# Beginning of an attention and expert kernel: query weights loaded first, their mean from sums of pairs, output weights split later, variances on ScalarE

## Chip, cores and metric

One core of a Trainium2 chip runs the kernel. The metric is the device time of one execution in microseconds (us). The engines are named as in the profile: PE (TensorE), DVE (VectorE), ACT (ScalarE), POOL (GpSimd), SP (the queue of SyncE).

## What is computed

A batch of 8 x 512 tokens of width 512 passes a cross attention (16 query heads, 2 key and value heads of width 32, rotary positions, a key mask) and then a feed-forward layer with 8 experts, two per token, and one shared expert. What the change touches is the first layer norm and the three projections:

```python
m = jnp.mean(x, axis=-1, keepdims=True); v = jnp.var(x, axis=-1, keepdims=True)
xn = (x - m) / jnp.sqrt(v + 1e-5)
Q = rope(xn @ wq); K = rope(ctx @ wk); V = ctx @ wv      # wq 512x512, wk and wv 512x64
x = x + softmax(where(mask == 0, -1e9, Q @ K.T / sqrt(32))) @ V @ wo
```

## The kernel before

The attention runs batch by batch (B = 8), each in TT = 4 tiles of 128 tokens and DC = 4 chunks of 128 features. The layer norm is folded into the query projection. The mean over features is taken out of the weights instead of out of x: `mean_of_weights` (L690) multiplies the four quarters of wq with a constant matrix of 1/512 and so has the mean over all 512 rows in one PSUM bank, and VectorE subtracts it from every quarter (L1013). The standard deviation is applied to the projected queries: `projected_q` (L928) turns them by the rotary tables and scales by rstd.

Products that need more than one pass are split: a value is rounded to a high part (an ACT copy or POOL cast to fp32r) and a low part (the difference), and `product` (L730) makes three matmuls of them. So wq (L624 high, L1016 low), x transposed (L555 high, `x_low` L895 low) and wo (`split_wo` L494) are all split. x comes in twice, as rows (`x_in`, for the statistics) and transposed (`xT_in`, for the projection).

There is one stream of instructions per engine, in an order written out by hand. Each engine runs a part named "start", which prepares the queries, keys and values of batch 0, then "first", four-fold loops over batches ("middle"), "last" and "end". The change touches the "start" alone. Its order before, engine by engine:

- SP loads ident and pick (constants), the four quarters of wq, then per tile xT and ctx for tiles 0 and 1, x rows for tiles 0 and 1, and for tiles 2 and 3 ctx, xT and x rows, each after its slot is free (L329, L337, L341). The x rows of tile t + 2 wait for the statistics of tile t. Then come the mask, wo, two pieces of expert weights and copies of turned queries (L361).
- ACT issues the loads of wk, wv and two rotary tables, then rounds xT 0, the four centred quarters, xT 1, 2 and 3, and copies turned keys.
- DVE casts the constants (L1007 to L1009), makes the low part of xT 0, centres the four quarters, makes their four low parts, then the low part of xT 1 and the statistics of tile 0 (`stats_of` L879, `moments_of` L884). Per tile it then turns k and copies v (`projected_kv` L919), takes the statistics of the next tile, turns q (L928) and makes the low part of the tile after the next. It adds the last tile's two rotary parts itself (L1030).
- POOL makes rstd by a power (`inverse_root` L456), finishes k (`finish_k` L467) and adds the two rotary parts of q of tiles 0 to 2 (`finish_q` L485). With the part "first" it begins to split wo, which `split_wo` does in two operations of 128x2048.
- PE waits for the constants, makes the mean, and then per tile the k and v product (L698), the q product (L736) and the turning of the keys before (L705). With all four tiles of q added it turns them (L712) and makes the first scores.

The tile `q_sin` has no second buffer: a tile's q is turned only when the addition of the tile before is done. wo is loaded into the half of q that batch 0 doesn't use.

## Time and profile before

| what | value |
|---|---|
| median of three runs | 1428.33 us (1426.19 to 1428.5) |
| the profiled execution | 1431.77 us |
| its span, first to last instruction | 1429.7 us |
| mean granted clock of PE | 0.992 |
| busy in the span: PE, DVE, ACT, POOL | 96%, 67%, 59%, 41% |

A busy share is the time in which an engine had an instruction running, as part of the span; PE's ends are modelled. The chain of waits follows the work that ended last back from the end of the kernel, so what stands on it decides when the kernel ends. In rows of a timeline the first number is the start in us from the span's start, the second the duration in us, then the engine, the line of the kernel, the operation, the tiles written and read and their shapes; in brackets stands the idle time of the engine before the instruction and what ended it.

### The profile page before, as it was taken

The numbers are of one execution on the slowest core, as the hardware profiler recorded it, in microseconds if no ns is written. First come the engines' busy times: TensorE is split into PE (matmuls) and PEld (weight loads), VectorE is DVE, ScalarE is ACT, GpSimd is POOL, SyncE is SP. The second block draws the span as 40 slices with busy tenths as digits, with TensorE's granted clock in tenths as the row PEclk, the third lists the DMA queues.
The fourth block names the chain that finished last, engine by engine and source line by source line (L and its number), as shares of the span: only waits on it lengthen the run. The fifth ranks groups of instructions, "written<-read, shape, count | busy, mean of one in ns | idle before, by whom it ended". The sixth has DMA issues, their size and how long they took to land.

```text
span 1429.7 us, 28293 instructions
## 1 busy us (share of the span) xinstructions
PE 1375.3 (96%) x8114; PEld 1068.1 (75%) x8114; DVE 962.9 (67%) x2653; ACT 845.2 (59%) x1951; POOL 580.4 (41%) x718
## 2 busy tenths in 40 slices
PE   6798999999999999999899999999999999999997
PEld 4575777777777777777576777877778888888885
DVE  5888889889898898988776666666653433334342
ACT  2688979889798897988983222222213444434342
POOL 3342433424334243343154333333334555555553
PEclk9799999999999999999999999999999999999999
DMA  5545455465554645545366232222257779785652
GB/s 202 144 122 154 135 173 156 137 194 138 174 157 137 196 131 177 159 135 156 102 197 220 64 108 82 80 82 82 76 142 204 200 174 280 183 198 103 112 77 37
DMA packets 146069, 206.62 MB, mean 145 GB/s; under 512 B 35455, under 2 KB 73087, under 8 KB 145922
## 3 DMA queue, kind: packets, MB, share of 16 engines
q1 hardware_dynamic: 124850, 167.44, 38.5%
q0 software_dynamic: 17952, 33.64, 12.9%
q10 hardware_dynamic: 3120, 3.74, 0.8%
q8 instruction: 73, 1.20, 0.4%
q14 instruction: 74, 0.61, 0.2%
HBM read 105.49 MB, written 69.35 MB: 122 GB/s over the span
## 4 chain that ended last, share of the span: by engine, by line
PE 81%; DVE 5%; ACT 5%; issue 3%; POOL 2%; DMA 2%; SPq 1%; another core or an unknown queue 0%; DVEq 0%; POOLq 0%; ACTq 0%
PE psum L1480 13%; PE psum L1482 13%; PE psum L1481 12%; PE psum L687 12%; PE psum L802 7%; PE psum L781 6%; PE psum L732 3%; PE psum L733 3%; PE psum L734 3%; ACT a_probs L585 3%; PE psum L1547 2%; ACT a_probsT L591 2%; PE psum L702 1%; DVE a_probs L947 1%; PE psum L1576 1%
## 5 line engine op out<-in xcount | busy, mean ns | idle before, releaser
L585 ACT ACTIVATE a_probs<-a_probs,a_low 128x512 f32<-128x512 f32 x512 | 366.7, 717 | 84.5 <-DVE a_low L947 82.9
L947 DVE CUSTOM_DVE_ANT_0 a_probs<-psum,a_bias 128x512 f32<-128x512 f32 x512 | 345.5, 686 | 75.6 <-PE psum L781 72.2
L687 PE MATMUL psum<-a_ident,a_probs 128*128 128x128 f32 x2048 | 311.0, 275 | 8.0 <-ACT a_probsT L591 5.8
L687 PEld LDWEIGHTS psum<-a_ident,a_probs 128*128 128x128 f32 x2048 | 245.3, 141 | 77.3 <-issue 27.2
L781 PE MATMUL psum<-a_kT,a_q_stack 128*128 128x512 f32 x512 | 247.2, 484 | 10.2 <-DVE a_low L947 5.4
L591 ACT ACTIVATE a_probsT<-psum 128x512 f32<-128x512 f32 x328 | 190.7, 582 | 10.0 <-PE psum L687 9.8
L1349 POOL DMA_INDIRECT out<-b_y,b_pairs_sb x71 | 112.7, 1587 | 149.8 <-DMA out<-b_y,b_pairs_sb 84.5
L1781 DVE SCALAR_TENSOR_TENSOR b_v_hidden<-b_v_hidden,psum 128x256 f32<-128x256 f32 x71 | 29.9, 421 | 164.6 <-ACT b_v_hidden L1445 97.1
L953 DVE COPY a_probsT<-psum 128x512 f32<-128x512 f32 x184 | 126.0, 685 | 6.0 <-PE psum L687 4.1
L1480 PE MATMUL psum<-b_w,b_vT_hi 128*128 x284 | 117.3, 413 | 0.0
L802 PE MATMUL psum<-a_probsT,a_v 128*32 128x512 f32 x1024 | 116.7, 595 | 0.0
L781 PEld LDWEIGHTS psum<-a_kT,a_q_stack 128*128 128x128 f32 x512 | 97.9, 191 | 19.1 <-issue 9.8
L1482 PE MATMUL psum<-b_w,b_vT_lo 128*128 x284 | 111.5, 393 | 0.0
L507 POOL CAST a_w_hi<-a_w_raw 128x256 fp32r<-128x256 f32 x96 | 38.5, 401 | 178.1 <-DMA w_halves<-a_w_lo 109.2
L1481 PE MATMUL psum<-b_w,b_vT_hi 128*128 x284 | 110.7, 390 | 0.0
L1445 ACT ACTIVATE b_v_hidden<-psum 128x256 f32<-128x256 f32 x71 | 27.3, 385 | 130.8 <-PE psum L1482 127.2
L585 ACT ACTIVATION_READ_ACCUMULATOR a_probs<-a_probs,a_low 128x1 f32 x512 | 97.4, 190 | 0.0
L1333 POOL DMA_INDIRECT b_rows<-xn_rows,b_pairs_sb x71 | 74.0, 1042 | 34.1 <-issue 32.3
L1257 POOL DMA_INDIRECT pairs<-b_pair,b_slot x64 | 67.9, 1060 | 34.9 <-DVE b_token L1736 18.7
L1247 POOL TENSOR_TENSOR b_rstd<-b_moments,a_half 128x1 f32<-128x1 f32 x32 | 19.4, 606 | 154.1 <-DVE b_moments L1656 154.0
L802 PEld LDWEIGHTS psum<-a_probsT,a_v 128*32 128x32 f32 x1024 | 29.9, 109 | 63.6 <-issue 61.6
L1389 ACT ACTIVATE b_act_half<-psum 128x512 f32<-128x512 f32 x32 | 19.1, 598 | 96.9 <-PE psum L1482 94.2
(217 smaller groups left out, 3059.1 us busy)
## 6 DMA issues: line engine op xcount, KB each, us to landing
b_w<-w_halves SPq DMA_DIRECT2D x16, 1536.0 KB
a_q_stack<-a_qT_hi SPq DMA_DIRECT2D x254, 64.0 KB, 2.0
a_q_stack<-a_qT_lo SPq DMA_DIRECT2D x253, 64.0 KB, 2.0
w_halves<-a_w_hi SPq DMA_DIRECT2D x96, 128.0 KB, 2.0
w_halves<-a_w_lo SPq DMA_DIRECT2D x96, 128.0 KB, 2.0
a_xT_in<-in_x_turned SPq DMA_DIRECT2D x32, 256.0 KB, 3.0
a_ctx_in<-in_ctx SPq DMA_DIRECT2D x32, 256.0 KB, 3.0
a_x_in<-in_x SPq DMA_DIRECT2D x32, 256.0 KB, 3.3
```

The costliest lines, as they stand in the source:

```text
L585: nc.scalar.activation(probs[:, h % 2, t], probs[:, h % 2, t], ACT.Exp, bias=low[:, h % H, t:t + 1], scale=-1.0, accum_out=total[:, h // G ...
L591: nc.scalar.activation(probsT[:, ring(h, t)], psum[:, t_bank(h, t)], ACT.Copy).then_inc(s["t_freed_act"], 1)
L687: last = nc.tensor.transpose(out[:, P * i:P * (i + 1)], src(i), identity[:])
L781: nc.tensor.matmul(psum[:, t % 2], q_stack[:, stack_slot(h), P * t:P * (t + 1)], kT[:, batch, at // REP], start=True, stop=True).then_inc( ...
L802: last = nc.tensor.matmul(psum[DK * j:DK * (j + 1), OUT, P * t:P * (t + tiles)], v[:, batch, c, DK * (h // REP):DK * (h // REP + 1)], turn ...
L947: nc.vector.tensor_tensor_reduce(probs[:, h % 2, t], psum[:, t % 2], bias[:, t], 1.0, HUGE, ALU.add, ALU.min, low[:, h % H, t:t + 1]).then ...
L953: nc.vector.tensor_copy(probsT[:, ring(h, t)], psum[:, t_bank(h, t)]).then_inc(s["t_freed_vec"], 1)
L1333: pool.indirect_dma_start(out=rows[:, n % X_SLOTS], out_offset=None, in_=xn_all, in_offset=bass.IndirectOffsetOnAxis(ap=pairs_sb[:, n, 0:1 ...
L1349: pool.indirect_dma_start(out=out_all, out_offset=bass.IndirectOffsetOnAxis(ap=pairs_sb[:, n, 0:1], axis=0), in_=y[:, n % Y_SLOTS], in_off ...
L1480: nc.tensor.matmul(out, lh, rh, start=start, stop=False)
L1481: nc.tensor.matmul(out, lh, rl, start=False, stop=False)
L1482: return nc.tensor.matmul(out, ll, rh, start=False, stop=stop)
```

## The change

SP now issues two quarters of wq first, ACT the other two ahead of its own loads; ident and pick follow xT 0 and ctx 0. VectorE adds the quarters in pairs, and the mean takes two matmuls over the sums; PE's wait for the constants moves behind the mean. Centring and low parts of the quarters alternate, two quarters apart. In the "start" the sum and the centred sum of squares of each x tile come from ScalarE (a Copy scaled by -1/512 and a Square with that as bias, both with an accumulator), and GpSimd divides the second by 512 and adds epsilon; VectorE's statistics go out of the "start". GpSimd splits wo only after the four q tiles are added, quarter by quarter.

```diff
--- before.py
+++ after.py
@@ -180,7 +180,7 @@
     RING = (2, 3, 4, TURN)
 
     names = "const_in kv_in ident_in wo_in mask_in wq_rounded wo_rounded wo_split weights_split consts_ready half_ready bias_ready "
-    names += "stats_ready aggregated moments_ready rstd_ready mean_filled wq_centred xT_rounded "
+    names += "stats_ready aggregated moments_ready rstd_ready wq_added mean_filled wq_centred xT_rounded "
     names += "xT_split q_filled q_rotated kv_filled kv_read kT_filled kT_ready "
     names += "qT_filled qT_rounded qT_split inverse_filled inverseT_ready spread_filled spread_ready wo_filled x2_ready "
     names += "q_added k_added k_rounded k_split k_ready "
@@ -387,13 +387,14 @@
 
         def body(part, b, par, more=True):
             if part == "start":
+                for c in range(2):
+                    sp.dma_start(probs[:, 0, c], wq[P * c:P * (c + 1)]).then_inc(wq_in[0], 16)
+                load_xT(b, 0)
+                load_ctx(b, 0)
                 for dst, src in ((ident, k["ident"]), (pick_raw, k["pick"])):
                     sp.dma_start(dst[:], src).then_inc(s["ident_in"], 16)
-                for c in range(DC):
-                    sp.dma_start(probs[:, 0, c], wq[P * c:P * (c + 1)]).then_inc(wq_in[c // 2], 16)
-                for t in range(2):
-                    load_xT(b, t)
-                    load_ctx(b, t)
+                load_xT(b, 1)
+                load_ctx(b, 1)
                 for t in range(2):
                     load_x_rows(b, t)
                 for t in range(2, TT):
@@ -453,6 +454,12 @@
         body("last", B - 1, 1, False)
         body("end", B, 0, False)
     def on_gpsimd(pool, following):
+        def moments_of(b, t):
+            pool.wait_ge(s["stats_ready"], upto(b, "xT", t))
+            alone(pool, s["passed"])
+            wait_count(pool, s["rstd_ready"], upto(b, "xT", t - 1))
+            nc.gpsimd.tensor_scalar(moments[:, 1:2], stats[:, TT + t % 2:TT + t % 2 + 1], 1.0 / D, EPS, ALU.mult, ALU.add).then_inc(s["moments_ready"], 1)
+
         def inverse_root(b, t):
 
             pool.wait_ge(s["moments_ready"], upto(b, "xT", t))
@@ -494,9 +501,14 @@
         def split_wo(par):
             pool.wait_ge(s["wo_in"], 16)
             alone(pool, s["passed"])
-            nc.gpsimd.tensor_copy(wo_hi[:], q[:, 1 - par]).then_inc(s["wo_rounded"], 1)
+            pool.wait_ge(s["q_added"], TT)
+            for c in range(DC):
+                last = nc.gpsimd.tensor_copy(wo_hi[:, c], q[:, 1 - par, c])
+            last.then_inc(s["wo_rounded"], 1)
             pool.wait_ge(s["wo_rounded"], 1)
-            nc.gpsimd.tensor_tensor(wo_lo[:], q[:, 1 - par], wo_hi[:].bitcast(F32), ALU.subtract).then_inc(s["wo_split"], 1)
+            for c in range(DC):
+                last = nc.gpsimd.tensor_tensor(wo_lo[:, c], q[:, 1 - par, c], wo_hi[:, c].bitcast(F32), ALU.subtract)
+            last.then_inc(s["wo_split"], 1)
 
         def split_piece(b, n):
             pool.wait_ge(w_in[n % 2], b * (8 * PIECES) + 16 * (n // 2 + 1))
@@ -513,10 +525,12 @@
                 nc.gpsimd.memset(ones[:], 1.0 / D).then_inc(s["half_ready"], 1)
                 nc.gpsimd.memset(half[:], -0.5).then_inc(s["half_ready"], 1)
                 pool.wait_ge(s["half_ready"], 2)
+                moments_of(b, 0)
                 inverse_root(b, 0)
                 for t in range(TT):
                     finish_k(b, t)
                     if t + 1 < TT:
+                        moments_of(b, t + 1)
                         inverse_root(b, t + 1)
                         finish_q(b, par, t)
                 return
@@ -554,6 +568,14 @@
             wait_count(act, s["q_filled"], upto(b, "q", t - (2 if part == "start" else 1)))
             nc.scalar.activation(turned_x_in(part, t)[0], xT_in[:, t % 2], ACT.Copy).then_inc(s["xT_rounded"], 1)
 
+        def squares_of(b, t):
+            n = upto(b, "xT", t)
+            act.wait_ge(x_loaded[t % 2], b * 32 + (48 + 16 * (t // 2)))
+            nc.scalar.activation(spread[:], x_in[:, t % 2], ACT.Copy, scale=-1.0 / D, accum_out=stats[:, t:t + 1]).then_inc(s["aggregated"], 1)
+            act.wait_ge(s["aggregated"], n)
+            wait_count(act, s["moments_ready"], n - 2)
+            nc.scalar.activation(att[:], x_in[:, t % 2], ACT.Square, bias=stats[:, t:t + 1], scale=1.0, accum_out=stats[:, TT + t % 2:TT + t % 2 + 1]).then_inc(s["stats_ready"], 1)
+
         def turned_q(part, b, i):
             act.wait_ge(s["qT_filled"], upto(b, "qT", i))
             for j in range(GH):
@@ -614,6 +636,8 @@
 
         def body(part, b, par):
             if part == "start":
+                for c in range(2, DC):
+                    act.dma_start(probs[:, 0, c], wq[P * c:P * (c + 1)]).then_inc(wq_in[1], 16)
                 act.dma_start(wkv[:, :, 0:KV], wk.rearrange("(c p) n -> p c n", p=P)).then_inc(s["kv_in"], 16)
                 act.dma_start(wkv[:, :, KV:2 * KV], wv.rearrange("(c p) n -> p c n", p=P)).then_inc(s["kv_in"], 16)
                 for dst, src in ((rope_k, k["rope_k"]), (rope_q, k["rope_q"])):
@@ -624,6 +648,9 @@
                     nc.scalar.activation(wq_hi[:, c], probs[:, 0, c], ACT.Copy).then_inc(s["wq_rounded"], 1)
                 for t in range(1, TT):
                     turned_x(part, b, t)
+                    if t == 1:
+                        squares_of(b, 0)
+                    squares_of(b, t)
                     if t >= 2:
                         turned_k(part, b, par, t - 2)
                 turned_k(part, b, par, TT - 2)
@@ -658,8 +685,6 @@
         bodies(act, body)
 
     def on_tensor(pe, following):
-        pe.wait_ge(s["ident_in"], 32)
-        pe.wait_ge(s["consts_ready"], 3)
 
         def wait_emptied(b, kind, i, back):
 
@@ -690,9 +715,9 @@
         def mean_of_weights():
 
             pe.wait_ge(s["half_ready"], 2)
-            for c in range(DC):
-                pe.wait_ge(wq_in[c // 2], 32)
-                last = nc.tensor.matmul(psum[:, 1], ones[:], probs[:, 0, c], start=(c == 0), stop=(c == DC - 1))
+            for r in range(2):
+                pe.wait_ge(s["wq_added"], r + 1)
+                last = nc.tensor.matmul(psum[:, 1], ones[:], probs[:, 1, r], start=(r == 0), stop=(r == 1))
             last.then_inc(s["mean_filled"], 1)
 
         def project_kv(part, b, t):
@@ -828,6 +853,8 @@
         def body(part, b, par):
             if part == "start":
                 mean_of_weights()
+                pe.wait_ge(s["ident_in"], 32)
+                pe.wait_ge(s["consts_ready"], 3)
                 pe.wait_ge(s["kv_in"], 32)
                 for t in range(TT):
                     project_kv(part, b, t)
@@ -1003,26 +1030,27 @@
 
         def body(part, b, par):
             if part == "start":
+                for r in range(2):
+                    dve.wait_ge(wq_in[r], 32)
+                    nc.vector.tensor_tensor(probs[:, 1, r], probs[:, 0, 2 * r], probs[:, 0, 2 * r + 1], ALU.add).then_inc(s["wq_added"], 1)
                 dve.wait_ge(s["ident_in"], 32)
                 nc.vector.tensor_copy(ident_r[:], ident[:]).then_inc(s["consts_ready"], 1)
                 nc.vector.tensor_copy(pick[:], pick_raw[:]).then_inc(s["consts_ready"], 1)
                 nc.vector.tensor_scalar(inverseT[:].rearrange("p (t n) -> p t n", t=TT), ident[:].unsqueeze(1).broadcast_to([P, TT, P]), 0.0, None, ALU.mult).then_inc(s["consts_ready"], 1)
                 x_low(part, b, 0)
                 dve.wait_ge(s["mean_filled"], 1)
-                for c in range(DC):
-                    nc.vector.tensor_tensor(probs[:, 0, c], probs[:, 0, c], psum[:, 1], ALU.subtract).then_inc(s["wq_centred"], 1)
-                for c in range(DC):
+                for c in range(DC + 2):
+                    if c < DC:
+                        nc.vector.tensor_tensor(probs[:, 0, c], probs[:, 0, c], psum[:, 1], ALU.subtract).then_inc(s["wq_centred"], 1)
+                    if c < 2:
+                        continue
+                    c -= 2
                     dve.wait_ge(s["wq_rounded"], c + 1)
                     nc.vector.tensor_tensor(wq_lo[:, c], probs[:, 0, c], wq_hi[:, c].bitcast(F32), ALU.subtract).then_inc(s["weights_split"], 1)
                 x_low(part, b, 1)
-                stats_of(b, 0)
-                moments_of(b, 0)
                 dve.wait_ge(s["const_in"], 32)
                 for t in range(TT):
                     projected_kv(part, b, par, t)
-                    if t + 1 < TT:
-                        stats_of(b, t + 1)
-                        moments_of(b, t + 1)
                     projected_q(part, b, par, t)
                     if t + 2 < TT:
                         x_low(part, b, t + 2)
```

## Rows read from the trace of the kernel before

**Rows 1.** Chain of waits, first 75 us; columns: start us, us, what.

```profile
2.37 5.69 DMA a_probs<-in_L_xattn_wq
8.20 6.69 PE psum L695 x8
14.91 2.48 DVE a_probs L1013 x4
17.39 2.41 DVE a_wq_lo L1016 x4
...
40.96 2.00 DMA a_q_stack<-a_qT_lo
```

**Rows 2.** DMA issues at 3.81, 15.80 and 23.86: count, KB, us to landing.

```profile
a_xT_in<-in_x_turned SPq DMA_DIRECT2D x1, 256.0 KB, 6.3
...
a_ctx_in<-in_ctx SPq DMA_DIRECT2D x1, 256.0 KB, 2.6
...
a_q<-in_L_xattn_wo SPq DMA_DIRECT2D x1, 1024.0 KB, 9.1
```

**Rows 3.** Stretches of 2 us; last three columns: PE clock, DMA share, GB/s.

```profile
2.00:4.00 2.00, 0.00 (x0) 0.00 (x0) 0.00 (x0) 1.18 (x1) 0.00 (x0) 1.00 0.94 219
4.00:6.00 2.00, 0.00 (x0) 0.00 (x0) 0.70 (x3) 0.10 (x1) 0.00 (x0) 1.00 0.96 256
6.00:8.00 2.00, 0.00 (x0) 0.00 (x0) 0.00 (x0) 0.00 (x0) 0.00 (x0) 1.00 1.03 378
8.00:10.00 2.00, 1.80 (x2) 0.84 (x3) 0.00 (x0) 0.00 (x0) 0.00 (x0) 1.00 1.04 402
```

**Rows 4.** Timeline, PE's weight loads at the end of the mean.

```profile
13.45 0.34 PEld L695 LDWEIGHTS psum<-a_probs,a_ones 128*128 128x128 f32 x1 [0.52 <-issue]
14.28 0.19 PEld L702 LDWEIGHTS psum<-a_wkv,a_ctx_in 128*128 128x128 f32 x1 [0.50 <-issue]
```

**Rows 5.** Timeline, the table load of ScalarE and operations of VectorE.

```profile
2.82 1.28 ACT L555 ACT_TABLE_LOAD   x1 [2.82 <-issue]
...
20.32 0.69 DVE L882 BATCH_NORM_STATS2 a_stats<-a_x_in 128x6 f32<-128x512 f32 x1
...
21.56 0.23 DVE L906 TENSOR_TENSOR a_k_cos<-psum,a_rope_k 128x64 f32<-128x64 f32 x1
...
28.52 0.68 DVE L898 TENSOR_TENSOR a_attT_lo<-a_xT_in,a_attT_hi 128x512 fp32r<-128x512 f32 x1
...
35.39 2.36 DVE L1030 TENSOR_TENSOR a_q<-a_q,a_q_sin 128x512 f32<-128x512 f32 x1
...
40.28 2.92 DVE L1033 TENSOR_SCALAR a_bias<-a_probsT 128x2048 f32<-128x2048 int32 x1
```

**Rows 6.** The page's costliest groups: count, busy us, mean ns, idle before.

```profile
L585 ACT ACTIVATE a_probs<-a_probs,a_low 128x512 f32<-128x512 f32 x512 | 366.7, 717 | 84.5 <-DVE a_low L947 82.9
...
L585 ACT ACTIVATION_READ_ACCUMULATOR a_probs<-a_probs,a_low 128x1 f32 x512 | 97.4, 190 | 0.0
```

**Rows 7.** Timeline, operations of GpSimd.

```profile
0.87 0.10 POOL L514 MEMSET a_half<- 128x1 f32 x1
...
23.02 0.24 POOL L478 CAST a_k_stack<-a_k_rot 128x64 fp32r<-128x64 f32 x1 [0.25 <-POOL a_k_rot L471]
...
24.91 1.66 POOL L487 TENSOR_TENSOR a_q<-a_q,a_q_sin 128x512 f32<-128x512 f32 x1 [0.27 <-DVE a_q_sin L907]
...
28.16 0.55 POOL L461 TENSOR_TENSOR a_rstd<-a_moments,a_half 128x1 f32<-128x1 f32 x1
...
32.47 1.26 POOL L487 TENSOR_TENSOR a_q<-a_q,a_q_sin 128x512 f32<-128x512 f32 x1
...
35.31 1.90 POOL L497 CAST a_wo_hi<-a_q 128x2048 fp32r<-128x2048 f32 x1
```

**Rows 8.** Stretches of 2 us behind the start; the clock is third from the end.

```profile
34.00:36.00 2.00, 0.00 (x0) 0.00 (x0) 1.97 (x4) 0.00 (x0) 1.49 (x5) 0.68 0.00 0
...
50.00:52.00 2.00, 2.00 (x11) 1.82 (x10) 1.70 (x4) 1.11 (x3) 0.00 (x0) 0.55 0.89 279
```

## Prediction, made before the changed kernel was run

> **What bounds the kernel now.** I read the page's busy shares first: PE is busy for 96% of the span, so after the beginning nothing but PE's work, or a wait that holds it up, makes time. Then the chain of waits over the first 75 us, because the change touches only that stretch. It shows a beginning with hardly any PE work that is itself a chain [rows 1]: the second quarter of the query weights lands at 8.06, eight matmul records for the column mean run to 14.9, VectorE centres and splits four quarters until 19.8, then the chain alternates between VectorE and GpSimd [rows 7], and VectorE's last q addition, 2.36 from 35.39, ends at 37.75 [rows 5]. I call 37.75 T (the four query tiles are added, PE may turn them) and 14.91 C (VectorE begins to centre). What follows T is a fixed sequence (transposes, splits, a stack copy that lands at 42.96, scores), and after that PE is loaded. A shift of T should therefore arrive whole at the end.
>
> The next view was the DMA issues with their landing times [rows 2] and the traffic in 2 us stretches [rows 3]. While the ACT queue moves wk, wv and rope tables the engines carry 219 and 256 GB/s; with only the 2 KB rows of the SP queue, 378 and 402.
>
> The timeline gave the rest [rows 4, 5]. **The mean runs slowly**: 8 records in 6.69 us are 0.84 each and their weight loads take 0.34, while the first load of the next product at 14.28 takes 0.19. The granted clock reads 1.00 in both places, but durations say that PE was at its lower level (1.2 GHz) until about 14.2 and at 2.4 GHz after it. **VectorE's last q addition takes 2.36**, where a two-input operation of the same shape takes 0.68: it was issued just as GpSimd's cast of wo (1.90, from 35.31) began, and ended 0.54 after that cast [rows 5, 7].
>
> **The change part by part.**
>
> *Weights first.* Four quarters of 262 KB, 1,049 KB in all, now lead both queues. Bytes begin to move at 2.0 [rows 3]. At 378 to 402 GB/s they take 2.6 to 2.8 us, to about 4.7. Landing comes later than the bytes: xT of tile 0, issued at 3.81, lands 6.3 later at 10.1 [rows 2]; 1,966 KB lie up to its end (ident and pick 131, wq 1,049, ACT's four 524, itself 262), and the three stretches from 2.0 to 8.0 moved 1,706 and the next 804 per 2 us, so its bytes were through at 8.65, a lag of 1.45. A quarter alone takes 2.6 from issue [rows 2]; 0.87 + 2.6 + three more of 0.65 gives 5.4. I take 5.9 (between 5.4 and 6.2) for both pairs, against 8.06.
>
> *Mean from sums.* Two additions of 0.68 on VectorE are new (the low part at 28.52 has this shape [rows 5]); the first is on the path, the second lies beside PE's first product. PE starts at 5.9 + 0.7 = 6.6 and does four records instead of eight: 4 x 0.84 = 3.35, so the mean is there at 10.0 against 14.9.
>
> *The identity goes behind.* VectorE now meets its wait for ident and pick after the additions, and behind that wait stand the two casts, the zeroing of inverseT and the low part of xT 0: 0.7 and 0.6 us, then the centring. The SP queue has xT 0 and ctx 0 ahead of ident and pick: 655 KB from 4.7 on, with the ACT queue's 524 KB beside them. Lower bound, SP alone at 390 GB/s: 4.7 + 1.7 + 1.45 = 7.8. Upper bound, the same mix as now: 655 KB of SP and 524 KB of ACT took from 2.0 to 8.06 [rows 1, 3], 6.1 us, so 10.8. I take 9.6, nearer the upper end since the slow rows of wk and wv lie in it. Casts and low part, 1.3, bring C to 10.9; by the lower end C is the mean's 10.1, by the upper 12.1. So C comes 4.0 us earlier (2.8 to 4.8). The matmuls of k and v 0 wait for the same constants; PE has nothing else then, at no cost.
>
> *Centring and splitting interleaved.* The same eight operations, 4.9 us in all, but the first split quarter is ready at C + 2.5 instead of C + 3.1. PE's first query tile is paced by the fourth: no change at its end, C + 5.8.
>
> *Variances to ScalarE.* VectorE loses per tile 0.69 of statistics, the aggregate and the addition of epsilon: 20.32 to 21.56, 1.24 [rows 5]; four times 5.0 us. ScalarE gains a Copy and a Square with accumulators: by the Exp rows 0.72 and 0.19 each [rows 6], some 1.9 per tile with the wait between them, 7.6 in all. ScalarE is idle for most of this stretch. Queued behind the first two tiles' squares on it is xT 2, begun at C + 8.4 instead of C + 6.3; its low part is due on VectorE after q 0 is turned, at about C + 9.1, so it is just covered. If that cover is missing, PE's third tile is up to 1 us later, and has 1.5 of slack against GpSimd. SP's load of x rows 2 waits for the first squares (C + 6.4; now C + 6.1), and the last x rows, mask and wo queued behind it go out up to 2 us later relative to C; wo, which takes 9.1 to land [rows 2], is there by 29 against T of 33. No cost. Whether Square needs another table load is not shown; one would cost the 1.28 of the load at 2.82 [rows 5], beside other work.
>
> *GpSimd gets the moment.* From C + 7.5 to T, GpSimd is the bound: k, root and q addition repeat every 3.8 us (two periods from 24.91 to 32.47) [rows 7]. Each of three further tiles gains a 128x1 operation and a wait for it. Bounds for the operation: 0.10 (a fill of 128x1) and 0.55 (the power of 128x1), nearest the cast of 128x64 at 0.24; the wait 0.25 [rows 7]. I take 0.45 a tile, 1.35 in all; bounds 1.05 and 2.4. The two q additions that took 1.66 instead of 1.26 had waited for VectorE's low part beside them [rows 7]; VectorE now does that part earlier, beside the moment or root. I count neither gain nor loss, and 0.8 either way as bound. A small operation need not be held up so: the root from 28.16 to 28.71 kept its 0.55 and the low part from 28.52 its 0.68 [rows 5, 7]. The GPSIMD Engine Reference of the Trainium skill (section Specifications) says that GpSimd's SBUF interfaces are shared with VectorE, with contention for VectorE instructions that have two SBUF inputs. By that rule each low part would hold up the moment or the root it meets; that is one rival below, and here the row speaks against it for an overlap of 0.19 only.
>
> *wo split later.* The split waits for T, so the last q addition takes 0.68: 1.68 back. GpSimd is then busy with wo until about T + 9, and its next work, a root of the following batch, comes much later. VectorE's bias (2.92 from 40.28 beside the split [rows 5]) has to get in between pieces of at most 1.3, and is due only at the first scores, T + 6.2. No cost.
>
> From C to T: 22.85 now, less 0.1 (q 0 turned a little sooner), plus 1.35, less 1.68: about 22.4, a gain of 0.4 (from 1.4 lost to 1.5 gained).
>
> **Sum.** 4.0 + 0.4 = 4.4 us, bounds 1.4 and 6.3. The profiled execution took 1431.77, of it 1429.7 span and 2.07 around it; it would take 1427.4. The median of the three runs is 1428.33, 3.4 below that execution; the same 4.4 off it gives 1423.9.
>
> **The rivals.**
>
> *The identity is late.* C is 12.1: gain 2.8 + 0.4 = 3.2, 1425.1. For it: the mix was that slow. Against it: SP's rows ahead of ident are long ones now. 20%.
>
> *GpSimd eats it.* The moment costs 0.8 a tile and VectorE's low parts of tiles 2 and 3 hold up the small operations, 0.4 each time: T is C + 24.3, 1.4 lost, gain 2.6, 1425.7. For it: GpSimd is the bound from C + 7.5, and the change adds work there only. 12%.
>
> *The clock stays low (the slower side).* The mean gives PE half its earlier run of work, and the granted clock can also rise late: after T it falls to 0.50 at 34:36 and is back only in 50:52 [rows 8], though scores start at 43. At the lower level a tile of k, v and q takes 8 us instead of 4, against GpSimd's 4.3. Slack takes 1.5 of it. If the first two tiles run low, PE's second tile ends 5.8 late and T about 3 late: gain 1.4, 1426.9. If three do, it is 4 more: 1431, slower. It decides from the point at which the low level lasts into the third tile. Against it: the level rose behind work that began at 8.2, and again behind work that began at 43, with gaps; here work begins at 6.6 and has one short gap before the projection. The page TensorE: Matmul & The Clock Gate of the Trainium skill (section What's actually happening) says that the throttled state is the default and activity releases it; the slow mean agrees, and by it less work ahead of the projection means a later release. 8%.
>
> *No difference that shows*: a gain under 0.2%, for a reason I don't see. 5%.
>
> **How the numbers follow.** Forecast 1423.9, 55%. About 0.2%, 2.9 us, is what a measurement of this kernel can tell from no change. The forecast's gain of 4.4 lies 1.5 above that and the runs scatter by 2.3, so I give it 49 faster and 6 same; the late identity 13 and 7; GpSimd 6 and 6; the clock 3 faster, 1 same, 4 slower; the rest 4 same and 1 slower. Together 71, 24, 5. The range takes both bounds and a us of scatter: 1421.0 to 1427.9.
>
> **What the profile would show.** First weight sum at 5.4 to 6.2; four mean records, not eight, done near 10; ident's cast near 9.6 and the first centring within 0.1 of the low part's end; the last q addition at 0.68; GpSimd's q additions every 4.2 to 4.4 us; T near 33.3. A first weight sum after 7, a projection with 0.39-long matmuls at twice their spacing, or a q addition held up by ScalarE's squares would prove me wrong.

## The result, and the profile after

| | before | changed kernel |
|---|---|---|
| median of 22 executions each, us | 1428.57 | 1425.51 |
| lowest and highest | 1426.19 to 1432.76 | 1423.11 to 1428.39 |
| ratio, 95% interval | 1 | 0.9978 (0.9972 to 0.9983) |
| span of the profiled execution | 1429.7 | 1422.5 |
| C, VectorE begins to centre | 14.91 | 11.06 |
| T, the four q tiles are added | 37.75 | 32.93 |
| mark: the first product with the values begins | 69.19 | 63.91 |

The change makes the kernel faster by 3.06 us, by the interval 2.4 to 4.0. The forecast was 4.4. The two profiled spans lie 7.2 apart, far more than the medians: a profile is one execution, and most of what follows is about that.

The chain of waits of the changed kernel, first 75 us (start, us, what), answers to [rows 1]:

```profile
3.51 6.32 DMA a_pick_raw<-c_pick
9.85 0.23 DVE a_ident_r L1037
10.21 0.34 DVE a_inverseT L1039
10.55 0.60 DVE a_xT_lo L925
11.15 1.79 DVE a_probs L1044 x3
...
15.32 0.62 ACT a_spread L574 x2
15.97 0.82 ACT a_att L577 x2
...
17.05 0.20 POOL a_moments L461
...
21.21 1.25 POOL a_q L494
25.46 1.24 POOL a_q L494
29.35 1.24 POOL a_q L494
32.24 0.70 DVE a_q L1058
...
35.68 1.99 DMA a_q_stack<-a_qT_lo
```

The weights have left the chain. Its first link is now pick, the second of the constants (issued behind xT 0 and ctx 0), then the casts and the low part, then the centring. From 14.17 the chain goes over ScalarE, with the squares of tile 0 (15.32 to 16.79), to the first moment on GpSimd, and stays on GpSimd until the third q addition. The stack copy lands at 37.67; in [rows 1] it landed at 42.96.

The DMA issues of the first 14 us (count, KB, median us to landing) and the traffic in two stretches, for [rows 2, 3]:

```profile
a_probs<-in_L_xattn_wq ACTq DMA_DIRECT2D x2, 256.0 KB, 3.8
a_probs<-in_L_xattn_wq SPq DMA_DIRECT2D x2, 256.0 KB, 4.2
...
a_pick_raw<-c_pick SPq DMA_DIRECT2D x1, 64.0 KB, 6.3
```

```profile
2.00:4.00 2.00, 0.00 (x0) 0.00 (x0) 0.00 (x0) 0.03 (x1) 0.00 (x0) 1.00 0.96 300
4.00:6.00 2.00, 0.00 (x0) 0.00 (x0) 0.05 (x1) 1.25 (x1) 0.00 (x0) 1.00 1.03 327
```

With the long rows of wq in front, 2:4 carries 300 GB/s where it carried 219. The timeline of VectorE, PE's weight loads, ScalarE and GpSimd (start, us, engine, line, operation, idle time before), for [rows 4 to 7]:

```profile
5.95 1.30 DVE L1035 TENSOR_TENSOR a_probs<-a_probs 128x512 f32<-128x512 f32 x2 [5.95 <-DMA a_probs<-in_L_xattn_wq]
6.79 3.66 PE L720 MATMUL psum<-a_probs,a_ones 128*128 128x512 f32 x4 [6.79 <-DVE a_probs L1035]
...
8.63 0.34 PEld L720 LDWEIGHTS psum<-a_probs,a_ones 128*128 128x128 f32 x1 [0.52 <-issue]
...
15.97 0.72 ACT L577 ACTIVATE a_att<-a_x_in,a_stats 128x512 f32<-128x512 f32 x1
...
16.60 0.19 ACT L577 ACTIVATION_READ_ACCUMULATOR a_att<-a_x_in,a_stats 128x1 f32 x1
...
17.05 0.19 POOL L461 TENSOR_SCALAR a_moments<-a_stats 128x1 f32<-128x1 f32 x1 [16.08 <-ACT a_att L577]
...
19.73 0.74 POOL L461 TENSOR_SCALAR a_moments<-a_stats 128x1 f32<-128x1 f32 x1
19.74 0.68 DVE L925 TENSOR_TENSOR a_xT_lo<-a_xT_in,a_xT_hi 128x512 fp32r<-128x512 f32 x1
...
20.65 0.55 POOL L468 TENSOR_TENSOR a_rstd<-a_moments,a_half 128x1 f32<-128x1 f32 x1 [0.18 <-POOL a_moments L461]
...
21.17 1.28 POOL L494 TENSOR_TENSOR a_q<-a_q,a_q_sin 128x512 f32<-128x512 f32 x1
...
32.24 0.69 DVE L1058 TENSOR_TENSOR a_q<-a_q,a_q_sin 128x512 f32<-128x512 f32 x1
...
35.00 1.36 DVE L1061 TENSOR_SCALAR a_bias<-a_probsT 128x2048 f32<-128x2048 int32 x1
35.36 5.80 POOL L510 TENSOR_TENSOR a_wo_lo<-a_q,a_wo_hi 128x512 fp32r<-128x512 f32 x4
```

The weights are there at 5.95, four records make the mean by 10.45, still with the slow weight loads of 0.34, and the last q addition takes 0.69. The second moment begins together with VectorE's low part and lasts 0.74 where the first lasts 0.19. The stretches that answer to [rows 8] (the clock is third from the end):

```profile
14.00:16.00 2.00, 2.00 (x6) 1.47 (x6) 2.00 (x5) 1.79 (x5) 0.00 (x0) 0.50 0.30 110
...
34.00:36.00 2.00, 0.00 (x0) 0.00 (x0) 1.61 (x2) 0.63 (x2) 1.92 (x4) 0.53 0.13 32
...
44.00:46.00 2.00, 1.74 (x12) 1.32 (x10) 0.98 (x2) 1.47 (x4) 0.00 (x0) 0.91 0.93 271
```

The clock falls to 0.50 twice: at the first q tile, which it had not done before, and behind T, where it is back in 44:46. There it is low for some 10 us in this profile and some 14 in the two other profiles of the change; in both profiles of the kernel before it was some 17.

### The profile page after: what moved, and what is told of

It is laid out like the page before. It is cut to its first block, busy times and chain, and to the rows that moved or that the text cites. A ratio compares the mean times of both kernels' runs of the same rounds, so it can differ in the third digit from the quotient of the medians.

```text
span 1422.5 us, 28299 instructions
## 1 busy us (share of the span) xinstructions
PE 1372.7 (96%) x8110; PEld 1066.6 (75%) x8110; DVE 957.0 (67%) x2643; ACT 850.8 (60%) x1967; POOL 582.6 (41%) x728
## 4 chain that ended last, share of the span: by engine, by line
PE 84%; DVE 4%; ACT 4%; issue 3%; POOL 2%; DMA 2%; SPq 1%; POOLq 0%; DVEq 0%; ACTq 0%
PE psum L1508 13%; PE psum L1510 13%; PE psum L712 13%; PE psum L1509 13%; PE psum L827 7%; PE psum L806 7%; PE psum L757 3%; PE psum L758 3%; PE psum L759 3%; ACT a_probs L607 2%; PE psum L1575 2%; PE psum L727 2%; DVE a_probs L974 1%; ACT a_probsT L613 1%; PE psum L1604 1%
## 5 line engine op out<-in xcount | busy, mean ns | idle before, releaser
L1377 POOL DMA_INDIRECT out<-b_y,b_pairs_sb x71 | 113.2, 1594 | 149.2 <-DMA out<-b_y,b_pairs_sb 86.8
L1361 POOL DMA_INDIRECT b_rows<-xn_rows,b_pairs_sb x71 | 73.6, 1037 | 32.9 <-issue 30.9
```

The costliest lines, as they stand in the source:

```text
L1361: pool.indirect_dma_start(out=rows[:, n % X_SLOTS], out_offset=None, in_=xn_all, in_offset=bass.IndirectOffsetOnAxis(ap=pairs_sb[:, n, 0:1 ...
L1377: pool.indirect_dma_start(out=out_all, out_offset=bass.IndirectOffsetOnAxis(ap=pairs_sb[:, n, 0:1], axis=0), in_=y[:, n % Y_SLOTS], in_off ...
```

## The experiments

Each kernel was profiled once and timed beside the kernel before, some 5 to 12 executions each. These runs were spread over three chips; each ratio is to the kernel before on the same chip. The marks of the profiles, in us from the start of the span, with "rest" for what lies between the mark and the end; instructions behind the mark are the same in all of them:

| kernel | C | T | mark | rest | ratio to before (95%) |
|---|---|---|---|---|---|
| before, first profile | 14.91 | 37.75 | 69.19 | 1360.5 | |
| before, again | 14.39 | 35.55 | 68.41 | 1357.6 | 1.0000 (0.9991 to 1.0009) |
| changed, first profile | 11.06 | 32.93 | 63.91 | 1358.6 | 0.9978 (0.9972 to 0.9983) |
| changed, second | 11.29 | 33.00 | 64.47 | 1359.9 | 0.9977 (0.9968 to 0.9987) |
| changed, third | 11.21 | 32.91 | 63.92 | 1362.6 | 0.9982 (0.9967 to 0.9996) |
| weights first, alone | 11.38 | 34.62 | 66.07 | 1358.9 | 0.9992 (0.9980 to 1.0003) |
| wo later, alone | 13.22 | 34.39 | 65.40 | 1361.0 | 0.9990 (0.9981 to 0.9999) |
| squares on ScalarE, alone | 13.32 | 36.08 | 67.94 | 1360.6 | 1.0003 (0.9991 to 1.0014) |
| changed, without the squares | 11.00 | 32.57 | 63.59 | 1362.1 | 0.9962 (0.9947 to 0.9977) |
| changed, constants cast later | 10.87 | 32.58 | 64.15 | 1363.3 | 0.9978 (0.9961 to 0.9994) |
| changed, mean from four products | 12.25 | 33.98 | 65.40 | 1361.5 | 0.9985 (0.9973 to 0.9996) |
| changed, PE kept busy around T | 11.15 | 32.89 | 63.00 | 1359.0 | 0.9959 (0.9943 to 0.9975) |
| the same, PE busy from the start, constants later | 8.83 | 30.60 | 60.70 | 1361.9 | 0.9953 (0.9937 to 0.9969) |
| the same without the squares | 8.84 | 32.10 | 62.45 | 1360.1 | 0.9971 (0.9954 to 0.9987) |

**Both kernels again, unchanged.** My theory was that the start and the rest both scatter; the rival, that the start keeps its gain and 2 us of it are given back behind the mark.

> The kernel before, unchanged, for a second profile. Mark: the first product with the values (PE, 32 matmuls), at 69.25 in the profile of before and 63.98 in that of the change, 5.27 earlier, while the medians of 22 runs differ by 3.06 only. Theory 'scatter': what lies behind the mark (1360.5 of the span before, 1358.5 with the change) and the start both differ from execution to execution, and the two first profiles were a slow and a fast one; the mark is then 68 to 70 here, and the rest anything from 1356 to 1362. Theory 'given back': the mark is 69.2 within 0.3, and the rest is some 2 us shorter than that of the changed kernel.

> The changed kernel, unchanged, for a second profile. Theory 'scatter': the mark moves by more than 0.5 between profiles of the same kernel (63.5 to 66), with the stretch at the low clock behind T, and the rest has the same mean as before. Theory 'given back': the mark is again 64.0 within 0.3, and the rest is some 2 us longer than in the kernel before. Both: ratio to before 0.9978 within 0.001.

> The changed kernel again, a third profile. Theory 'scatter': what lies behind the mark was 1357.6 to 1363.3 in ten profiles of kernels that are the same from there on, so here anything in that range; the mark 63.5 to 64.5, T 32.9 to 33.0, the time 3.0 to 3.5 below before. Theory 'given back': the rest is above 1359.5 again and the mark 64.

The kernel before gave T 2.2 us earlier than in its first profile, with the same code. Timeline of this second profile of the kernel before:

```profile
7.82 6.53 PE L695 MATMUL psum<-a_probs,a_ones 128*128 128x512 f32 x8 [7.82 <-DMA a_probs<-in_L_xattn_wq]
...
34.86 0.69 DVE L1030 TENSOR_TENSOR a_q<-a_q,a_q_sin 128x512 f32<-128x512 f32 x1
35.14 2.16 POOL L497 CAST a_wo_hi<-a_q 128x2048 fp32r<-128x2048 f32 x1 [0.30 <-DMA a_q<-in_L_xattn_wo]
...
38.09 4.89 DVE L1033 TENSOR_SCALAR a_bias<-a_probsT 128x2048 f32<-128x2048 int32 x1
```

Here wo landed 0.30 too late for GpSimd's cast, the last q addition slipped in ahead of it and took 0.69 instead of the 2.36 of [rows 5]. The bias paid instead: 4.89 beside the split, where it takes 2.92 in [rows 5] and 1.36 to 2.25 when the split is in pieces. T came 2.2 earlier and the mark only 0.8. The three profiles of the changed kernel hold T within 0.1 and the mark within 0.6; the mark expected to move by more than 0.5 moved by 0.56, so on that point the expectation barely held. The rest runs from 1357.6 to 1363.3 over the table without a sign of which kernel it belongs to: 1360.5 and 1357.6 before, 1358.6, 1359.9 and 1362.6 after. The theory of a 2 us longer rest isn't borne out (the third profile, mark 63.92 and rest 1362.6, fits either theory), but with that scatter 1 us of it can't be excluded.

The traces show where the rest scatters. The fifth product with the values begins 86.8 to 86.9 behind the first in all eleven profiles without extra matmuls, so nothing is given back there. The largest scatter comes at about 760, from the start of PE's first matmul of the feed-forward layer to its router: 13.5 to 13.8 us in six of these profiles, with rests of 1357.6 to 1360.6, and 16.2 to 18.1 in the other five, with rests of 1361.0 to 1363.3. In those five a late load of x stands on the chain of waits, PE's longest wait there is 2.2 to 4.0 instead of 1.1 to 1.3, and its granted clock falls to 0.50. In the chain of the third profile of the change (start, us, what):

```profile
758.03 5.55 DMA a_x_res<-in_x
```

This holds for one of the four profiles that begin as the kernel before and for four of the seven with the weights first, too few to tell chance from a give-back of about 1 us.

**The parts one by one.** The weights alone:

```diff
+ wq 0 and 1 first on SP, wq 2 and 3 first on ACT, ident and pick behind ctx 0
+ sums of pairs on VectorE, mean from two matmuls, centring and low parts alternate
  (statistics on VectorE, wo split in two operations, as before)
```

> Only the order of the loads, the mean from sums, the constants behind and the centring interleaved; statistics stay on VectorE and wo is split as before. Theory 'parts add up': C (first centring) at 11.15 as in the changed kernel, C to T 22.8 as before, T at 34.0, so 3.7 of the 4.8 us by which T came earlier, time 3.7 below before if all arrives. Rival 'the variances carry it': without them VectorE is late and T is at 36 or later, under 2 us.

T is at 34.62, 3.1 earlier than in the first profile of before and 0.9 earlier than in the second, between the theory's 34.0 and the rival's 36. The time moved by 1.1 us (interval 2.9 faster to 0.4 slower): the 3.7 of the theory lie outside, and by time alone this part isn't told from nothing. C came as expected; C to T is 23.2 with a long q addition again (2.35). That this part counts in time too shows where it comes on top of the later split: with both, in the kernel without the squares below, the interval (0.9947 to 0.9977) lies clear of that of the split alone (0.9981 to 0.9999), though on another chip.

wo alone:

```diff
+            pool.wait_ge(s["q_added"], TT)
-            nc.gpsimd.tensor_copy(wo_hi[:], q[:, 1 - par])
+            for c in range(DC): nc.gpsimd.tensor_copy(wo_hi[:, c], q[:, 1 - par, c])
```

> Only the later split of wo. Theory: the last q addition of VectorE takes 0.69 instead of 2.36, T is 1.7 earlier at 36.1, and the time 1.7 below before. Rival: the split, now 9 us long behind T, holds up VectorE's bias or the first scores, and nothing is gained.

The q addition takes 0.69, the bias 1.36, the time is 1.4 us less (0.1 to 2.7). T at 34.39 is earlier than expected because C is, with the very code of the kernel before up to there: the weights landed at 7.69 and the mean's eight records took 5.49, not 6.68:

```profile
7.69 5.49 PE L700 MATMUL psum<-a_probs,a_ones 128*128 128x512 f32 x8 [7.69 <-DMA a_probs<-in_L_xattn_wq]
```

So the level of PE's clock rose inside the mean in this execution (its weight loads take 0.34 up to 10.38 and 0.19 from 11.73), and behind most of it in the first profile. In the four profiles in which the beginning is that of the kernel before, C is 14.91, 14.39, 13.32 and 13.22; the mean begins there, with the landing of the weights, at 8.20, 7.82, 7.12 and 7.69, and takes 6.68, 6.53, 6.17 and 5.49.

The squares alone, and the change without them:

```diff
+ squares_of on ScalarE, moments_of on GpSimd   (first kernel: added to before)
- squares_of on ScalarE, moments_of on GpSimd   (second: taken out of the change, statistics back on VectorE)
```

> The squares on ScalarE and the moments on GpSimd alone; weights and wo as before. Theory 'GpSimd is the bound': C as before (13.2 to 14.9), GpSimd's q additions 4.2 and 3.9 apart instead of 3.8 but each 1.27 long, T within 0.7 of C + 21.2 to 22.9; time within 0.7 us of before. Rival: VectorE's 5.0 us less bring T 1 us or more nearer to C, and the time down by as much.

> The change without its third part: statistics stay on VectorE, GpSimd gets no moment. Theory 'GpSimd is the bound': with statistics on VectorE the chain from C to T is as long as with the squares on ScalarE (23.2 with the weights alone, less 1.67 for the q addition: 21.6, against 21.8 in the changed kernel), T at 33.0, time within 0.5 us of the changed kernel, 1425. Rival 'VectorE is the bound': its 5.0 us of statistics come back, T at 35 or later, time 1427 or more.

T came out as the theory said in both. The squares alone change nothing that can be measured. Without them the change isn't slower (0.9962 against 0.9977 to 0.9982, intervals that meet; by these ratios it is some 2 us faster, where the theory allowed 0.5; that isn't told from chance), and C to T is 21.6 against 21.7 to 21.9. Taking 5.0 us of work off VectorE bought nothing. The rows of GpSimd without the squares:

```profile
20.98 1.66 POOL L488 TENSOR_TENSOR a_q<-a_q,a_q_sin 128x512 f32<-128x512 f32 x1 [0.27 <-DVE a_q_sin L915]
...
24.76 1.66 POOL L488 TENSOR_TENSOR a_q<-a_q,a_q_sin 128x512 f32<-128x512 f32 x1
```

They are 3.8 apart and 1.66 long, and the third follows at 28.95, 4.2 later, after a wait of 0.39 for VectorE; with the squares they are 4.25 and 3.9 apart and 1.27 long. VectorE's low part lies beside the long q additions in the one and beside the long moments in the other.

That GpSimd is the bound is right only with the squares, where the chain of waits stays on it until the third q addition. Without them the chain from C to T hardly touches it. With the weights alone it runs over VectorE, statistics included; in the changed kernel without the squares it runs over PE's products, of which the first eight ran at the low level (0.61 to 0.68 against 0.39 later):

```profile
13.63 0.68 PE psum L738
...
29.30 0.24 PE psum L740
```

The theory had T right and the reason wrong. From C to VectorE's last q addition it is 20.9 us with VectorE or PE on the chain and 21.0 to 21.2 with GpSimd: the three are within 0.3 of each other, and work taken off VectorE leaves the pace to the next.

**The mean.** The changed kernel with the mean from the four quarters:

```diff
-            for r in range(2): pe.wait_ge(s["wq_added"], r + 1); matmul(psum[:, 1], ones[:], probs[:, 1, r], ...)
+            for c in range(DC): pe.wait_ge(wq_in[c // 2], 32); matmul(psum[:, 1], ones[:], probs[:, 0, c], ...)
```

> The changed kernel with the mean made from the four quarters again, without the two sums. Theory 'half the mean is saved': PE starts 0.75 earlier, at 6.0, but runs eight records; with the low level through the first six C is 11.8 to 12.7 instead of 11.1, time 0.7 to 1.5 more than the changed kernel. Rival: the level rises early enough for the mean to end before 11.1, where the identity's casts end, and nothing changes.

```profile
6.14 6.07 PE L720 MATMUL psum<-a_probs,a_ones 128*128 128x512 f32 x8 [6.14 <-DMA a_probs<-in_L_xattn_wq]
```

C is at 12.25, 1.0 to 1.2 later, and T and mark follow by 1.0 and 0.9 to 1.5. The times don't separate the two (0.9985 against 0.9982 on the same chip). The profile shows that the sums save about 1 us, not the 3.4 that four fewer slow records and nothing else would give: the clock rises within the longer mean, and the identity limits the shorter one.

**The identity.** Casts of the constants moved behind the low part of xT 1:

```diff
-                dve.wait_ge(s["ident_in"], 32); casts of ident and pick, zero inverseT      # ahead of x_low 0
+                x_low(part, b, 1)
+                dve.wait_ge(s["ident_in"], 32); casts of ident and pick, zero inverseT
```

> The changed kernel with the casts of the constants moved behind the low part of xT 1 on VectorE, and PE's wait for them to the first turned keys. Theory 'ident is on the path': the first centring follows the mean directly, C at 10.4 instead of 11.1 to 11.3, T at 32.2, 0.8 us less in time, 1424.6. Rival: the chain is set from GpSimd's k 0 on, and the casts in front of it give the 0.7 us back; no change.

```profile
10.87 1.88 DVE L1041 TENSOR_TENSOR a_probs<-a_probs,psum 128x512 f32<-128x512 f32 x3 [2.13 <-PE psum L720]
```

VectorE now waits for the mean itself, but in this execution the weights were there at 6.24 and the mean at 10.83, so C gained 0.2 to 0.4 only, T 0.3 to 0.4, and the time nothing (0.9978). The identity stands on the chain, with the slow mean close behind it: moving one alone gives next to nothing.

**The clock.** Extra matmuls on PE, whose results nothing reads, where it waits:

```diff
+                for r in range(16): nc.tensor.matmul(psum[:, PRODUCT], wq_hi[:, 0, 0:P], wq_hi[:, 0], ...)
                 turn_q(part, b, par, HG)
                 turn_k(part, b, TT - 1)
+                for r in range(16): nc.tensor.matmul(psum[:, PRODUCT], wq_hi[:, 0, 0:P], wq_hi[:, 0], ...)
```

> The changed kernel with 16 extra matmuls on PE before the q tiles are turned and 16 behind it (on rounded weights, into the bank of q tile 0, which nothing reads any more), where PE otherwise waits. Theory 'the low clock behind T costs': the granted clock reads 1.00 throughout 30 to 60, the four turnings at T take 0.65 and the first scores 0.5 each instead of 0.8, and from T to the mark it is 28 to 29 us instead of 31.0 to 31.5; time 2 to 3 us less, and less scatter. Rival 'the stretch is bound by the stack copies and by VectorE': the clock is up and the mark moves by less than 0.5.

Two stretches of 2 us of that kernel, and the turning of q and the extra matmuls in its timeline:

```profile
38.00:40.00 2.00, 1.19 (x4) 0.37 (x2) 1.49 (x5) 0.89 (x3) 2.00 (x3) 1.00 0.76 182
...
42.00:44.00 2.00, 1.91 (x16) 1.53 (x13) 0.64 (x4) 2.00 (x7) 0.00 (x0) 1.00 0.77 221
```

```profile
28.53 3.86 PE L867 MATMUL psum<-a_wq_hi 128*128 128x512 f32 x16
32.95 0.66 PE L712 MATMUL psum<-a_ident,a_q 128*128 128x128 f32 x4 [0.56 <-DVE a_q L1063]
```

And of its chain of waits (start, us, what):

```profile
33.73 3.72 PE psum L871 x16
39.11 3.67 ACT a_probs L607 x10
```

The clock stays up, where the changed kernel reads 0.50 in these stretches, and T to the mark is 30.1 instead of 31.0 to 31.5. That is less than half of what the theory asked for and more than the rival allowed. Once PE runs at the upper level, ScalarE's ten Exps (3.67) set the pace, and the second batch of extra matmuls is itself a link of 3.72. And most of the gain does not last: the second product with the values begins at 89.00, against 89.06, 89.64 and 89.08 in the three profiles of the change. It is 26.0 behind the mark here and 25.2 in all profiles without extra matmuls; in between stands, on the chain of this kernel, a load of x rows (start, us, what):

```profile
71.85 4.30 DMA a_x_in<-in_x
```

The time is 5.9 us below before (3.6 to 8.1); its interval meets that of the changed kernel, and a gain of more than 0.6 over it is not explained by the beginning.

Both edits and 12 extra matmuls on the constant matrix from the start on:

```diff
             pe.wait_ge(s["half_ready"], 2)
+            for r in range(12): nc.tensor.matmul(psum[:, 0, 0:P], ones[:], ones[:], start=True, stop=True)
             for r in range(2): pe.wait_ge(s["wq_added"], r + 1); ...
```

> The two edits before together, and 12 extra matmuls on the constant matrix while PE waits for the weights. Theory: the mean's four records take 0.43 each instead of 0.84, so C is at 8.9, limited by xT 0's low part, T at 31, the mark at 59 to 60; time 5 us below the changed kernel, 1420.5. Rival: the matmuls ahead don't raise the clock by 6.7, or the centring waits for something else; then as the sum of the two edits, 1422.

```profile
1.03 5.43 PE L719 MATMUL psum<-a_ones 128*128 128x128 f32 x24 [1.03 <-POOL a_half L526]
...
6.81 1.98 PE L722 MATMUL psum<-a_probs,a_ones 128*128 128x512 f32 x4 [0.35 <-DVE a_probs L1043]
8.83 1.88 DVE L1048 TENSOR_TENSOR a_probs<-a_probs,psum 128x512 f32<-128x512 f32 x3 [0.37 <-PE psum L722]
```

The four records of the mean take 1.98 instead of 3.66. C is at 8.83, T at 30.60, the mark at 60.70, about as expected. The time isn't: 6.7 us below before is some 3.6 below the changed kernel, where 5 was expected. The ratio of 0.9953 (0.9937 to 0.9969) lies below the changed kernel's interval: this version beats both (4.4 to 9.0 us below before). Its second product with the values begins at 86.67, 2.4 to 3.0 earlier than in the change, about what C gained (2.2 to 2.5); the rest of the 3.6 is within the scatter. The same without the squares was to tell whether they help once the rest is quicker; there the constants' casts had to move behind q 0:

> Weights first and wo later without the squares on ScalarE, the casts of the constants behind q 0 on VectorE, and the extra matmuls on PE ahead of the mean and around the turning of q. Theory 'GpSimd is the bound': C 8.9, T 30.5, mark 60.6, as in the kernel with the squares and the same extra matmuls; time as there, 6.3 to 6.7 below before. Rival 'the squares help once the rest is quicker': T is 31.5 or later and the time 1 us more.

T is 1.5 later than with the squares, and the time 4.1 us below before (1.9 to 6.6), an interval that meets the other's. But in this kernel the casts stand on VectorE between q 0 and the low part of xT 2, and the second q addition came 5.45 behind the first (18.82 and 24.27) instead of 3.8. In PE's order a wait for these casts stands ahead of the first turned keys, and at that place 1.95 us without work are a link of the chain (start, us, what), until 20.5; the last of the casts' group, the zeroing of inverseT, ends at 20.42:

```profile
18.56 1.95 issue
```

So the place of the casts can account for the 1.5 by itself, and this kernel does not tell whether the squares help.

## Why the prediction was right, and by how much

The direction, the place and the chain were right, and the measured time lies in the range. The gain was 3.1 instead of 4.4.

*Weights first*: right. The first sum begins at 5.95, 6.11 and 5.97 in the three profiles of the change, against 5.9.

*The identity goes behind*: right. 9.85 to 10.07 against 9.6, C 11.06 to 11.29 against 10.9. That the constants and not the mean would set C was the middle of the sum, and the chain has it so.

**The step that was mis-sized** is "so C comes 4.0 us earlier", and above all its left side. 14.91 was the slowest C of four executions of that beginning; their mean is 13.96. With 11.18 as the mean C of the change (six profiles with its load order, its sums and its casts), C gains 2.8. Of the 0.95 on the left, half is the landing of the weights, on the average 7.7 instead of the 8.2 of the first profile. The other half is the mean, whose eight records the text took as 0.84 each, always. They took 6.68, 6.53, 6.17 and 5.49 us, since PE's level rises at another point of the mean in each execution. The [rows 4] on which this rests showed that rise, at the very end of the mean, and I didn't ask where else it could have come.

*GpSimd gets the moment*: C to T is 21.7 to 21.9, not 22.4. The operation costs 0.19 and its wait 0.18, 0.37 together against 0.45. Two of four moments met VectorE's low part and lasted 0.55 to 0.74, while the q additions all came down to 1.27. The row that I set against the rule (a root that kept its 0.55 beside a low part) misled me. The GPSIMD Engine Reference of the Trainium skill, section Specifications, has GpSimd's SBUF interfaces shared with VectorE, with contention for VectorE instructions that have two SBUF inputs. The trace agrees for an operation of 128x1 as well, 0.55 to 0.74 beside a low part against 0.19 elsewhere. The loss and the gain cancel, as assumed, for a reason that I had only as a bound.

*wo split later*: right in the q addition (0.69) and the bias (1.36 to 2.25). Wrong that 1.68 would always be paid before: when wo lands a little later, the addition escapes and the bias pays. By C to mark, 54.0 and 54.3 before against 52.7 to 53.2, the parts behind C are worth 1.2, where the text had 0.4 up to T and nothing behind it. It is the split of wo that carries this: C to mark is 54.0 to 54.7 in the four profiles with the old split and 52.2 to 53.3 in the seven with the new one (without extra matmuls), whether the squares are there or not.

*Variances to ScalarE*: no cost that shows in the time, as said, and no gain. But they do not lie beside the path: the squares of tile 0 are links of the chain, and GpSimd's first moment waits for them.

*A shift of T arrives whole*: shown for the first 87 us behind the mark, not settled to the end. 2.8 at C and 1.2 behind it make 4.0 at the mark. 3.1 were measured, 2.4 to 4.0. The rest scatters by 5.7 us from profile to profile, and the 0.9 between can be that, or a give-back further on, for which the late load of x at about 760 is a candidate; no run here tells them apart.

Of the rivals, "GpSimd eats it" (1425.7) and the late identity (1425.1) came closer to the measured 1425.5 than the forecast's 1423.9, but by luck and not by their mechanisms: C to T did not grow to 24.3, and C was not at 12.1. The reading of [rows 8] in the clock's rival was off: 34:36 reads 0.68, not 0.50, and lies ahead of T at 37.75. The low clock showed itself once more ahead of T in the change (0.50 in 14:16, first and third profile), within the slack that the text gave it: T was 32.9 to 33.0 in all three, and in the second profile the first q tile ran at the upper level (records of 0.39 to 0.50 where the others have 0.63). The first rise, however, came no later for the shorter mean: the first weight load of 0.19 is at 10.62 and 10.76 in the first and third profile, and at 11.73 to 14.28 in the four profiles with the old beginning.

## What to carry to other kernels

Before a term of a sum is taken from a row, see whether that row is the same in another execution; here a beginning of 15 us differed by 1.7 us between executions of the same code, more than the change was mis-sized by (1.3). Of an operation whose duration depends on the level of PE's clock, take both durations as bounds. And work taken off one engine buys nothing where others need as long: the five us of statistics gained nothing that could be measured, with the change and without it. Whether that is so is read from the chain of waits of the changed kernel, not from that of the kernel before.

## What the runs showed of the hardware

The granted clock in the profile reads 1.00 from the start of the span, though the mean's weight loads (0.34 against 0.19) show PE at its lower level until the first rise; only durations tell of it. Extra matmuls ahead of the weights halved the mean (1.98 against 3.66). And operations of GpSimd and VectorE that meet can trade places between executions: in the first profile of before the q addition and the bias are both held up beside the split of wo (2.36 against 0.69 and 2.92 against 1.36, together 3.2 us), in the second the bias alone is (4.89 against 1.36, 3.5 us). The landing of wo decides it, 2.0 us later in the second profile of before (23.35 + 11.6 = 34.95) than in the first (23.86 + 9.1 = 32.96):

```profile
a_q<-in_L_xattn_wo SPq DMA_DIRECT2D x1, 1024.0 KB, 11.6
```

This is its row among the DMA issues of that second profile (count, KB, median us to landing).
